# Prologue and epilogue of a two-layer sequence kernel in another order, with normalisations moved between ScalarE and VectorE

### Which function is being tuned?

```python
a = ln(x)
delta = softplus(a @ Wdelta + bdelta)
B_bar = delta * (a @ Wb + bb)
L = clip(cumsum(delta * -softplus(A), time), -20, 20)
h = exp(L) * cumsum(B_bar * exp(-shift_one(L)), time)
x = x + ln(h @ Wc + bc + a @ Wd + bd)
...
a = ln(x)                                   # 8 sequences of 1024 rows here
xr, xk = (mu * a + (1 - mu) * previous_row(a) for mu in (mu_r, mu_k))
out = sigmoid(xr @ W_r.T) * (relu(xk @ W_k.T) ** 2 @ W_v.T)
x = x + ln(out)
```

### What does the change do?

ScalarE no longer normalises block 2 of tile 0 in the prologue; VectorE does, as it did for blocks 1 and 3, from the mean and `rstd`. GpSimd leaves out the two operations that make the bias for these three blocks. In the epilogue the centring of the last four blocks by VectorE becomes a bias of minus the mean, made by VectorE (`mean_last`), and an activation on ScalarE (`centre_last`). The calls of `first()` and `last()` stand in another order on every engine, and the store of the tile before the last one stands ahead of the second block's. `step()` has the same calls in the same order.

```diff
+        ON_DVE = (1, 2, 3)
...
             def last():                       # SyncE
                 store(NT - 1, 1, NT // 2 - 1)
                 store_block(0)
+                store(NT, 0, NT // 2)
                 store_block(1)
-                store(NT, 0, NT // 2)
...
+            def centre_last(tb):              # ScalarE
+                act.wait_ge(nm[3], 2 * NT - 1 + tb)
+                nc.scalar.activation(gated(NT - 1, tb), gated(NT - 1, tb), ACT.Identity,
+                                     bias=nmr[:, 3, tb:tb + 1]).then_inc(centred, 1)
...
             def first():                      # ScalarE
+                xT_hi_block(0, 0)
                 weight_hi(0, 0)
-                xT_hi_block(0, 0)
-                xn_block(0, 0, 2)
...
+                mix_round(0, 0, 0)
                 scale_prev(0, 0, 2)
+                mix_round(0, 0, 1)
                 scale_prev(0, 0, 3)
-                mix_round(0, 0, 0)
-                mix_round(0, 0, 1)
+                decay(1)
+                mix_round(0, 0, 2)
+                scale_prev(0, 1, 0)
+                mix_round(0, 0, 3)
+                weight_hi(8, 3)
                 xn_block(2, 0, 0)
-                mix_round(0, 0, 2)
-                mix_round(0, 0, 3)
-                scale_prev(0, 1, 0)
...
-            def centre_last(tb):              # VectorE
+            def mean_last(tb):
                 dve.wait_ge(mvd[3], 4 * NT - 3 + tb)
-                v.tensor_scalar(gated(NT - 1, tb), gated(NT - 1, tb), mv[:, 3, tb, 0:1], None, ALU.subtract).then_inc(centred, 1)
+                v.tensor_scalar(nmr[:, 3, tb:tb + 1], mv[:, 3, tb, 0:1], -1.0, None, ALU.mult).then_inc(nm[3], 1)
...
             def first():                      # VectorE
                 xn_first_block(1)
-                weight_lo(0, 0)
+                xn_first_block(2)
                 a_negative()
                 xT_lo_block(0, 0)
                 xn_first_block(3)
+                weight_lo(0, 0)
...
                 input_term(0)
+                bias_sum()
                 ln1_stats(1, 1, 0, 2)
                 recurrence(0, 0)
+                state_split(0, 0)
                 ln1_stats(1, 1, 0, 3)
-                state_split(0, 0)
-                bias_sum()
...
             def last():                       # VectorE, its end
                 gate_stats(u, 2)
                 gate_half(0)
-                centre_last(2)
+                mean_last(2)
+                gate_half_stats(0)
                 gate_half(1)
-                gate_half_stats(0)
                 gate_half_stats(1)
                 gate_halves_joined()
+                mean_last(3)
                 y_add_last(2)
-                centre_last(3)
                 y_add_last(3)
...
             def first():                      # GpSimd
                 ln1_scales(1, 0)
+                weight_lo(6, 0)
+                weight_lo(7, 0)
+                ln1_scales(1, 2)
                 weight_lo(8, 0)
-                ln1_scales(1, 2)
-                weight_lo(6, 0)
                 weight_lo(6, 1)
-                weight_lo(7, 0)
...
+                scales(0, 0, TB, 12, 6)
+                weight_lo(7, 2)
+                weight_lo(7, 3)
                 weight_lo(8, 2)
...
-                scales(0, 0, TB, 12, 6)
-                weight_lo(7, 3)
```

More of the change, by code:

```diff
@@ L174, in after, with scales_left_out @@
             return not isinstance(t, int) or t >= n
+        def scales_left_out(n):
+            return len(ON_DVE) if not isinstance(n, int) else sum(tb < n for tb in ON_DVE)
         def part(n, c):
@@ L415, in first @@
                 t1(0, 1)
+                t1(0, 2)
                 keep_clock(2)
-                t1(0, 2)
                 t1(0, 3)
@@ L422, in first @@
                 proj_b(0)
+                att_x(0, 2)
+                att_x(0, 1)
                 att_x(0, 0)
                 t1(1, 0)
-                att_x(0, 2)
-                att_x(0, 1)
-                t1(1, 1)
                 att_h(0, 0)
                 att_h(0, 1)
+                t1(1, 1)
                 att_h(0, 2)
+                att_x(0, 3)
                 t1(1, 2)
-                att_x(0, 3)
                 t1(1, 3)
@@ L435, in first @@
                 proj_z(1)
+                att_x(1, 3)
                 att_x(1, 2)
-                att_x(1, 3)
                 t2(0, 0)
@@ L442, in first @@
                 t2(0, 3)
+                att_x(1, 1)
                 proj_b(1)
-                att_x(1, 1)
                 k_product(0, 0)
@@ L490, in last @@
                 att_x(NT - 1, 0)
+                proj_b(NT - 1)
                 att_x(NT - 1, 1)
-                proj_b(NT - 1)
+                att_x(NT - 1, 2)
                 k_product(NT - 2, 0)
@@ L654, in first @@
                 weight_hi(2, 3)
+                weight_hi(3, 0)
                 softplus_exp_log(0)
                 weight_hi(8, 0)
+                decay(0)
+                weight_hi(6, 0)
                 xn_block(1, 1, 0)
-                weight_hi(3, 0)
+                xn_block(1, 1, 1)
                 weight_hi(8, 1)
-                xn_block(1, 1, 1)
-                weight_hi(6, 0)
-                decay(0)
+                weight_hi(6, 1)
+                weight_hi(8, 2)
                 weight_hi(7, 0)
+                xT_hi_block(1, 0)
                 weight_hi(7, 1)
-                xT_hi_block(1, 0)
+                xn_block(1, 1, 2)
+                xn_block(1, 1, 3)
+                xT_hi_block(1, 1)
                 weight_hi(7, 2)
-                weight_hi(6, 1)
-                xn_block(1, 1, 2)
-                xT_hi_block(1, 1)
                 weight_hi(6, 2)
-                weight_hi(8, 2)
-                xn_block(1, 1, 3)
                 xT_hi_block(1, 2)
                 xT_hi_block(1, 3)
-                weight_hi(8, 3)
                 softplus_exp_log(1)
+                weight_hi(6, 3)
                 x1n_block(0, 0, 0)
@@ L715, in first @@
                 mix_round(0, 1, 2)
+                k_hi(0, 2)
                 mix_round(0, 1, 3)
+                sigmoid(0, 0)
+                sigmoid(0, 1)
                 k_square(0, 2)
-                sigmoid(0, 0)
                 k_hi(0, 3)
                 k_square(0, 3)
-                sigmoid(0, 1)
                 xT_hi_block(2, 0)
+                xT_hi_block(2, 1)
                 sigmoid(0, 2)
-                xT_hi_block(2, 1)
+                sigmoid(0, 3)
+                xT_hi_block(2, 2)
                 x1n_block(1, 1, 0)
                 x1n_block(1, 1, 1)
-                xT_hi_block(2, 2)
-                sigmoid(0, 3)
                 xT_hi_block(2, 3)
@@ L792, in last @@
                 softplus_exp_log(NT - 1)
+                u4_block(NT - 3, 2)
                 scale_prev(NT - 2, 0, 0)
                 scale_prev(NT - 2, 0, 1)
+                decay(NT - 1)
                 mix_round(NT - 2, 0, 0)
                 scale_prev(NT - 2, 0, 2)
+                scale_prev(NT - 2, 0, 3)
                 mix_round(NT - 2, 0, 1)
-                scale_prev(NT - 2, 0, 3)
                 mix_round(NT - 2, 0, 2)
@@ L801, in last @@
                 k_relu(NT - 2, 0)
[L802 to L805, removed]
                 k_hi(NT - 2, 0)
                 k_square(NT - 2, 0)
+                u4_block(NT - 3, 3)
                 k_relu(NT - 2, 1)
+                k_hi(NT - 2, 1)
+                scale_prev(NT - 2, 1, 0)
                 scale_prev(NT - 2, 1, 1)
-                k_hi(NT - 2, 1)
                 k_square(NT - 2, 1)
+                scale_prev(NT - 2, 1, 2)
                 k_relu(NT - 2, 2)
-                scale_prev(NT - 2, 1, 2)
                 k_hi(NT - 2, 2)
@@ L827, in last @@
                 x1T_block(NT - 1, 0)
+                sigmoid(NT - 2, 2)
+                sigmoid(NT - 2, 3)
                 x1n_block(NT - 1, 1, 1)
-                sigmoid(NT - 2, 2)
                 x1T_block(NT - 1, 1)
@@ L845, in last @@
                 scale_prev(u, 1, 1)
+                k_relu(u, 0)
                 scale_prev(u, 1, 2)
-                shift_last(0)
-                k_relu(u, 0)
+                scale_prev(u, 1, 3)
                 k_hi(u, 0)
-                scale_prev(u, 1, 3)
                 k_relu(u, 1)
                 k_square(u, 0)
+                shift_last(0)
                 k_hi(u, 1)
+                k_relu(u, 2)
+                k_hi(u, 2)
                 k_square(u, 1)
-                k_relu(u, 2)
                 k_relu(u, 3)
+                k_hi(u, 3)
+                u4_block(NT - 2, 0)
                 sigmoid(u, 0)
+                k_square(u, 2)
+                k_square(u, 3)
+                u4_block(NT - 2, 1)
+                sigmoid(u, 1)
                 shift_last(1)
[L859 to L865, removed]
+                sigmoid(u, 2)
                 u4_block(u - 1, 2)
-                sigmoid(u, 2)
                 sigmoid(u, 3)
@@ L870, in last @@
                 shift_last(2)
```

(107 more changed lines are left out.)

63 lines of the change are left out of this document (29 added, 34 removed).

### Where does the old version spend its time?

The page is one execution under the profiler, slowest core; times in us unless marked ns, Lnnn a source line. Parts: engine busy times, 40 slices in busy tenths (PEclk is TensorE's granted clock), DMA queues, the critical chain, the costliest instruction groups (busy, mean ns, idle before and its releaser), DMA issues.

```text
span 877.2 us, 12299 instructions
## 1 busy us (share of the span) xinstructions
PE 865.6 (99%) x3751; PEld 697.6 (80%) x3751; DVE 785.1 (90%) x1419; ACT 537.4 (61%) x869; POOL 309.3 (35%) x479
## 2 busy tenths in 40 slices
PE   9999999999999999999999999999999999999997
PEld 6777878888888888888888888888888888887885
DVE  7999998989989899998999989899898989979675
ACT  5586565747656576564756647586465756647562
POOL 4652415225251333414235242343414335131214
PEclk9999999999999999999999999999999999999999
DMA  9014344233343324344233343334344233431002
GB/s 343 7 47 97 48 97 97 72 87 64 71 90 87 87 65 96 48 96 96 59 89 68 74 93 75 90 75 96 48 91 89 67 87 48 97 49 48 1 1 96
DMA packets 254999, 68.74 MB, mean 78 GB/s; under 512 B 237440, under 2 KB 237440, under 8 KB 254464
## 3 DMA queue, kind: packets, MB, share of 16 engines
q1 hardware_dynamic: 254976, 68.46, 34.1%
HBM read 22.29 MB, written 16.78 MB: 45 GB/s over the span
## 4 chain that ended last, share of the span: by engine, by line
PE 85%; DVE 6%; POOL 3%; SPq 2%; DVEq 1%; issue 1%; ACT 1%; DMA 1%; POOLq 0%
PE av L288 13%; PE av L290 13%; PE av L289 13%; PE kr L288 13%; PE kr L289 13%; PE kr L290 13%; PE bb L289 1%; PE bb L288 1%; PE zb L288 1%; PE bb L290 1%; PE zb L289 1%; PE zb L290 1%; SPq L195 1%; DVEq L881 1%; SPq L219 1%
## 5 line engine op out<-in xcount | busy, mean ns | idle before, releaser
L1384 POOL TENSOR_TENSOR smalls<-smalls 128x2 f32<-128x2 f32 (+2 forms) x118 | 46.7, 396 | 426.9 <-DVE smalls L882 425.9
L880 DVE BATCH_NORM_STATS2 smalls<-x 128x6 f32<-128x512 f32 x192 | 129.2, 673 | 3.8 <-DMA x<-in_x_dram 2.6
L1439 POOL TENSOR_TENSOR x<-x,sig 128x512 f32<-128x512 f32 x60 | 83.5, 1404 | 105.4 <-ACT sig L558 105.3
L1386 POOL TENSOR_TENSOR smalls<-smalls 128x2 f32<-128x2 f32 (+2 forms) x118 | 108.2, 917 | 9.2
L558 ACT ACTIVATE sig<-sig,smalls 128x512 f32<-128x512 f32 x60 | 47.1, 806 | 100.6 <-POOL smalls L1395 100.6
L288 PE MATMUL kr<-mix_hi,wk_hi 128*128 128x512 f32 x256 | 101.1, 395 | 1.5 <-DVE mix_lo L986 1.5
L288 PE MATMUL av<-wv_hi,ka_hi 128*128 128x512 f32 (+1 forms) x260 | 102.0, 392 | 0.0
L289 PE MATMUL av<-wv_lo,ka_hi 128*128 128x512 f32 (+1 forms) x260 | 101.8, 392 | 0.0
L290 PE MATMUL av<-wv_hi,ka_lo 128*128 128x512 f32 (+1 forms) x260 | 101.8, 392 | 0.0
L288 PE MATMUL av<-wd_hi,xT_hi 128*128 128x512 f32 x256 | 101.2, 395 | 0.0
L289 PE MATMUL av<-wd_lo,xT_hi 128*128 128x512 f32 x256 | 101.1, 395 | 0.0
(11 more groups left out here) (138 smaller groups left out, 1930.6 us busy)
## 6 DMA issues: line engine op xcount, KB each, us to landing
x<-in_x_dram SPq DMA_DIRECT2D x15, 1024.0 KB, 5.1
out_dram<-x SPq DMA_DIRECT2D x15, 1024.0 KB, 4.3
xTs<-xn SPq DMA_DIRECT2D x224, 64.0 KB, 2.3
x1T<-x1n SPq DMA_DIRECT2D x224, 64.0 KB, 2.3
x<-in_x_dram SPq DMA_DIRECT2D x4, 256.0 KB, 3.2
x<-in_w_d_dram SPq DMA_DIRECT2D x1, 1024.0 KB, 7.5
xTs<-in_w_v_dram SPq DMA_DIRECT2D x1, 1024.0 KB, 11.9
x<-in_w_k_dram SPq DMA_DIRECT2D x1, 1024.0 KB, 13.8
```

What stands on the lines that cost most here:

```text
L880: v.bn_stats(stats[:, kind, tb % 2, :], in_ap).then_inc(bn[kind], 1)
L1384: g.tensor_tensor(vare[:, kind, s], mv[:, kind, s, 1], epsilon[:, 0:blocks], ALU.add).then_inc(ve[kind], 1)
L1386: g.tensor_tensor(rstd[:, kind, s], vare[:, kind, s], mhalf[:, 0:blocks], ALU.pow).then_inc(rs[kind], 1)
L1439: g.tensor_tensor(x1[:, par, tb, :], x1[:, par, tb, :], sig[:, tb, :], ALU.add).then_inc(y_done, 1)
```

### How fast was the old version?

| what | value |
|---|---|
| time, median of 3 runs | 879.42 us (879.11 to 879.98) |
| profiled execution, its own time | 878.96 us |
| span of its trace | 877.2 us |
| TensorE busy | 865.6 us, 99% of the span |
| VectorE, ScalarE, GpSimd busy | 785.1, 537.4, 309.3 us |
| TensorE busy from 110 to 800 us | 689.70 of 690.00 us |
| TensorE busy from 800 to 865.4 us | 65.40 of 65.40 us |
| TensorE and VectorE busy from 58 to 80 us | 21.93 and 21.35 of 22.00 us |
| last matmul begins | 870.43 us |
| last addition begins on VectorE | 873.92 us |

### Did it help?

The kernel needs nearly the same time, 0.24% less.

The changed kernel takes 877.36 us (877.08 to 877.79, 11 runs) against 879.47 us (879.02 to 879.98) before: 2.1 us less, ratio 0.9976 with a 95% interval of 0.9967 to 0.9985. The forecast was 877.5 us, so its sum was close. Its terms were not, as the rest shows: two errors of opposite sign nearly cancelled.

What follows compares the result with a forecast made beforehand. The prediction took TensorE to set the time, full from 58 us to its last product. Gains of 1.2 us (fourth prologue gap), 0.3 us (first three) and 0.45 us (tail) sum to 1.95 us, making 877.5 us, range 876.3 to 879.2 us.

Steps and rivals of the forecast that it cites:

- the epilogue, which was sized at 0.45 us: Tail behind TensorE's last product: last addition 0.35 us sooner, and perhaps 0.1 us from the large store issued earlier.
- TensorE is full from 58 us to its last product: Claim that TensorE sets the time there, so only its idle time in the prologue and the tail can be won.
- the prologue was sized at 1.5 us: Prologue gaps of TensorE: 1.2 us for the 1.18 us gap and 0.3 us for the first three gaps together.
- The 1.2 us for the closed gap in the prologue: TensorE's fourth prologue gap, 1.18 us, from ScalarE's order: expected to vanish with roundings and scales moved ahead, winning 1.2 us.
- the rival that the prediction named: VectorE, busy 21.35 of 22 us behind the gap, becomes the limit: about 880.0 us; slower by over 0.2% got 0.04.
- The first three gaps: TensorE's prologue idle times of 0.42, 0.71 and 0.26 us: 0.3 us to be won from them together.
- The first was forecast to close: The 0.42 us prologue gap closes, but most of it turns up again at the next product, proj_z(1), which waits for VectorE.
- `proj_z(0)` was forecast to start where it did: Prologue: VectorE takes over block 2's normalisation, about 0.55 us, and loses 0.41 us idle and a small operation; start stays.
- The tail was sized right: Behind TensorE's last product: VectorE's 0.48 us centring gives way to a tiny operation; last addition comes 0.35 us sooner.
- The 0.1 us for the earlier large store: In the tail: the large store issued earlier may give 0.1 us.

### Why was the prediction right in its sum and wrong in its terms?

**The main cause of the measured 2.1 us is the epilogue, which was sized at 0.45 us.** With the new epilogue alone the kernel takes 878.04 us against 879.65, so 1.6 us less; its trace shows 0.98 us of it between the last `proj_z` and TensorE's last matmul (87.89 us against 88.87), and 0.31 us behind. The step that failed is that TensorE is full from 58 us to its last product, so that only the prologue's gaps and the tail can be won. It was read from busy times of 689.70 of 690.00 us up to 800 us and 65.40 of 65.40 us behind. But between 792.73 and 804.58 us, across that border, the 48 matmuls of k (the mixed input times `wk`) took 11.85 us where the same 48 take 11.01 after the change. Of this, 0.59 us is one wait for VectorE's `mix_lo`, the low part of the mixed input, and only 0.30 us of it shows as idle time, since the end of a pipelined matmul is modelled. The page "Perfetto Trace Analysis" of the Trainium skill, section "Identifying the Most-Contended Engine", calls matmul busy time no good measure of how close TensorE is to its roofline, because matmuls are pipelined. The trace agrees that this busy time misleads: all of k's 11.85 us but 0.30 counts as busy.

That the sum came within 0.2 us of the measured time is luck: the prologue was sized at 1.5 us and gave 0.8 by the medians, and the epilogue gave 1.2 us more than its 0.45.

**What covers the wait is a product that needs no `mix_lo`, moved ahead: `att_x` (the input times `wd`) of the last tile's third block, 2.8 us of matmuls.** With the whole new epilogue but this call the kernel takes 880.43 us, 2.4 us more. Yet this move alone makes the kernel before slower, 881.18 us against 879.65: k ends later, ScalarE's `k_relu` waits for k, decay and the recurrence stand behind it, and VectorE's next `mix_lo` behind these, so r (the mixed input times `wr`) waits 0.81 and 0.98 us. Moving ScalarE's decay (880.61 us) and its squares (881.16 us) as well did not pay either, because VectorE's own order still held the last `mix_lo` back; with that order changed too it was 880.25 us. The gain belongs to the set. Of the 2.2 us from there to 878.04 the tail is 0.3. In the traces the rest is 0.9 us in r, which still waits for a `mix_lo`, and 1.1 us around two transposes that wait for ScalarE's `x1n`; which calls of the new order remove these was not tried one by one.

**The 1.2 us for the closed gap in the prologue did not come in.** The mechanism was seen rightly: the gap of 1.18 us inside `k_product(0, 0)` is gone but for one of 0.20 us three matmuls sooner, as ScalarE no longer holds two roundings behind a block that waits for GpSimd. But the next product, `r_product(0, 0)`, begins at 70.55 us, where it began at 70.56: TensorE waits there for 1.02 us. This is the rival that the prediction named, VectorE as the limit behind the gap, though it cost only the gain and did not make the kernel slower. The cause is not the amount of VectorE's work: one call on 128x4 elements (`x1_shift`), which the new order moved behind the recurrence, took 1.27 us since it stood beside a weight split of GpSimd. Back at its old place it takes 0.17 us, `r_product(0, 0)` begins at 69.42 us, and the kernel takes 876.43 us, 0.9 us less than the change. So most of the predicted 1.2 us was there to be had, and the new place of one small operation gave it away.

The page "SBUF — State Buffer" of the Trainium skill, section "Who interferes with whom", says that a VectorE instruction with two inputs in SBUF contends with a GpSimd instruction that reads SBUF, and that the second to be issued waits until the first has ended. The trace agrees: GpSimd's split runs from 61.98 to 63.34 us, and VectorE's tiny operation on two SBUF inputs, begun at 62.08, ends at 63.35 us.

**The first three gaps gave nothing, where 0.3 us was counted.** The first was forecast to close, as the split of the state moved ahead of a statistic. It grew from 0.42 to 1.45 us: TensorE gets there 0.94 us sooner, and the low part of the state, though it begins 0.91 us sooner, takes 1.70 us in place of 0.69 beside another weight split. The product behind it begins at 28.28 us where it began at 28.19. The next gap is 0.87 us where it was 0.71, the third is gone, and `k_product(0, 0)` behind all three begins at 54.95 us where it began at 54.74. For the new prologue as a whole the medians say 0.8 us less (878.82 against 879.65, with an interval from nothing to 1.6), and the starts in the traces 0.1 us. The two profiled executions with the new prologue lie 0.6 and 0.4 us over their medians, so the medians weigh more; where the gain lies in the kernel stays open.

**`proj_z(0)` was forecast to start where it did.** It began at 12.26, 12.42 and 12.70 us in the three kernels with the new prologue, 12.46 on average, and at 12.54 to 13.14 us in the eight with the old one, 12.79 on average. The ranges overlap; about 0.3 us may have been won there, where none was forecast.

**The tail was sized right.** 0.35 us was forecast from VectorE's centring of 0.48 us giving way to an operation of 0.15 us; the last matmul to the last addition went from 3.49 to 3.17 us, also with this part alone. The 0.1 us for the earlier large store did not show: from the last addition to the end it is 3.24 us with it, 3.22 us without, 3.28 us before.

### What carries over to other kernels?

Whether a product waits inside a full-looking engine is read from the starts of its matmuls against the same group elsewhere, not from the engine's busy share. When calls are reordered on engines that run in order, ask of each moved operation what stands behind it on every engine that waits for it: a product moved ahead delays every reader of the one it overtakes, and can cost more alone than the set gains. And a gap that closes is won only if the operands of the products behind it come sooner too; look for the next wait on the same releaser before counting it. A small operation is not cheap in every place: one on 128x4 elements cost 1.1 us more where it began beside a weight split of GpSimd.

### What did the runs show of the hardware?

A VectorE operation on two SBUF inputs that begins beside a weight split of GpSimd is lengthened by about the rest of that split, whatever its own size: the operation on 128x4 elements by 1.10 us with 1.26 us of the split left, and the low part of the state, 128x512, by 1.01 us with 1.15 us left. The latter took 0.69 us before the change (VectorE's timeline, kernel before):

```profile
27.44 0.69 DVE L960 TENSOR_TENSOR h_lo<-delta,h_hi 128x512 fp32r<-128x512 f32 x1
```

It took 1.70 us after it, beside a split that ends at 27.68 us (timelines of the changed kernel, VectorE and GpSimd):

```profile
26.53 1.70 DVE L976 TENSOR_TENSOR h_lo<-delta,h_hi 128x512 fp32r<-128x512 f32 x1
```

```profile
26.40 1.28 POOL L1440 TENSOR_TENSOR wr_lo<-sig,wr_hi 128x512 fp32r<-128x512 f32 x1 [1.71 <-ACT wr_hi L642]
```

It also works the other way: a split of GpSimd that begins 0.04 us behind VectorE's third `mix_lo` (56.52 to 57.21 us) took 1.81 us, where a split else takes 1.3, while VectorE's next operation, one of whose two large inputs lies in PSUM, kept its 0.74 us:

```profile
56.56 1.81 POOL L1440 TENSOR_TENSOR wr_lo<-sig,wr_hi 128x512 fp32r<-128x512 f32 x1
```

```profile
57.13 0.74 DVE L963 SCALAR_TENSOR_TENSOR cum<-bb,vecs,delta 128x512 f32<-128x512 f32 x1
```

TensorE's granted clock can fall to half behind two short waits in a row. In one trace it waited 0.75 and 0.98 us within 2 us, with 0.97 us of busy time from 814 to 816 us, and its clock was 0.50 from 817 to 820 us, which cost some 1.5 us. In another, with waits of 1.15 and 0.98 us, it was 0.50 from 818 to 820 us. In a third, with waits of 0.81 and 0.98 us, it stayed at 1.00. A single wait of 1.45 us, in the changed kernel ahead of 28.28 us, did not lower it. The two executions in which it fell took 2.05 and 1.4 us more than the medians of their kernels.
